# A two-stage graph convolution on one core: norms one group sooner, and one lo part in eight made by VectorE

## What was changed

`LEAD` goes from 3 to 2: the norms of group q - 2 are made in step q, the unit vectors of a group follow three steps after its statistics step instead of four, and the gram step four instead of five. The power buffer has one row less. On VectorE the two `unit_vectors` move from between the Newton steps to the front of the step, the four Newton steps run one behind the other, and `shift` is made for each batch by itself, the first before the second `bn_stats`. ScalarE takes relu, square and hi part of batch 0, then the root, then those of batch 1. TensorE does both sums of squares ahead of both gram steps; before, each sum stood ahead of its own gram step. For batch 0 of every fourth group (groups 4, 8, ... 28; 7 of 64 batches) VectorE leaves the unit vectors in PSUM, in the bank of the broadcast, ScalarE reads the hi part from there, and VectorE and not GpSimd subtracts for the lo part. The fewer zero matmuls at the start, and the loops counted from 0, go with it.

```diff
-    LEAD = 3
+    LEAD = 2
...
+        def on_vector(g, j):
+            return j == 0 and g % 4 == 0 and 0 < g
+        def split_before(g, j):
+            return sum(not on_vector(k, m) for k in range(g + 1) for m in range(G) if (k, m) < (g, j))
...
# GpSimd
-                    if 0 <= i - 4 < NG:
-                        b, k = (q - 4) * G + j, ((i - 4) * G + j) % 4
+                    if 0 <= i - LEAD - 1 < NG and not on_vector(i - LEAD - 1, j):
+                        b, k = (q - LEAD - 1) * G + j, ((i - LEAD - 1) * G + j) % 4
...
# ScalarE
-                    if j == 0:
-                        act.wait_ge(ln_ready, q)
+                    act.wait_ge(ln_ready, (q - 1) * G + j + 1)
...
+                    of = bank[j][:] if on_vector(i - LEAD - 1, j) else wide[:, ((i - LEAD - 1) * G + j) % 4]
+                    nc.scalar.activation(parts[:, b, 0, :], of, ACT.Copy).then_inc(hi_ready, 1)
+                new, old = 0 <= i - 1 < NG, 0 <= i - LEAD - 1 < NG
+                if new:
+                    relu(0)
+                    square(0)
+                if old:
+                    hi_part(0)
+                if i < NG + LEAD:
                     act.wait_ge(power_ready, q + 1)
                     nc.scalar.activation(root[:, i % 2], power[:, q], ACT.Sqrt).then_inc(root_ready, 1)
                 if new:
-                    relu(0)
-                if i < NG + LEAD and not second:
-                    take_root()
-                if new:
-                    square(0)
                     relu(1)
-                if second:
-                    take_root()
-                if old:
-                    hi_part(0)
-                if new:
                     square(1)
                 if old:
                     hi_part(1)
...
# VectorE
+                def split_unit_vectors():
+                    b = (q - LEAD - 1) * G
+                    dve.wait_ge(hi_ready, b + 1)
+                    nc.vector.tensor_tensor(parts[:, b, 1, :], bank[0][:], parts[:, b, 0, :],
+                                            ALU.subtract).then_inc(vector_lo_ready, 1)
...
+                if i >= LEAD + 1:
+                    unit_vectors(0)
+                    unit_vectors(1)
                 if LEAD <= i < NG + LEAD:
                     dve.wait_ge(summed, (q - LEAD + 1) * G)
...
-                if not first and i + 1 < NG:
+                if i > 0 and i + 1 < NG:
                     bn_stats(q + 1, i + 1, 0)
+                if i >= LEAD + 1 and on_vector(i - LEAD - 1, 0):
+                    split_unit_vectors()
                 if live:
                     dve.wait_ge(root_ready, q + 1)
-                    newton[0]()
-                if not first and i + 1 < NG:
+                    for part in newton[:3]:
+                        part()
+                    newton[3]().then_inc(inv_ready, 1)
+                    dve.wait_ge(inv_ready, q + 1)
...
+                if i < NG:
+                    make_shift(0)
+                if i == 0:
+                    make_shift(1)
+                    bn_stats(q + 1, i + 1, 0)
+                if i + 1 < NG:
                     bn_stats(q + 1, i + 1, 1).then_inc(stats_ready, 1)
-                if live:
-                    newton[1]()
-                if i > LEAD + 1:
-                    unit_vectors(0)
-                if live:
-                    newton[2]()
-                if i > LEAD + 1:
-                    unit_vectors(1)
-                if live:
-                    newton[3]().then_inc(inv_ready, 1)
...
+                if 0 < i < NG:
+                    make_shift(1)
...
# TensorE
-                    if i - 4 >= 1:
+                    if i - LEAD - 1 >= 1:
                         pe.wait_ge(wide_ready, b - 1)
+                        if on_vector(i - LEAD - 2, j):
+                            pe.wait_ge(vector_lo_ready, p + (i - LEAD - 2) // 4)
...
                 for j in range(G):
                     if 0 <= i - 2 < NG:
                         sum_squares(j)
-                    if i < 5:
-                        add_zeros(8 if i == 4 and j == 1 else 4 if i == 4 else 3)
-                    if 0 <= i - 5 < NG:
-                        gram_step((q - 5) * G + j, i - 5 == NG - 1 and j == G - 1)
+                    if i < 4:
+                        add_zeros(3 if i == 2 else 4 + 4 * j)
+                for j in range(G):
+                    if 0 <= i - LEAD - 2 < NG:
+                        gram_step((q - LEAD - 2) * G + j, i - LEAD - 2, j, p, i - LEAD - 2 == NG - 1 and j == G - 1)
```

More of the change, by code:

```diff
@@ L199, in adaptive_gcn_block @@
         lo_ready = sem("lo_ready")
+        vector_lo_ready = sem("vector_lo_ready")
         dve_step = sem("dve_step")
@@ L329, in _ @@
                     first_half(q + (i - 5), i)
-            for q in range(33, NG + 4):
+            for q in range(33, NG + LEAD + 1):
                 first_half(q, q)
@@ L380, in hi_part @@
                 def hi_part(j):
-                    b = (q - 4) * G + j
+                    b = (q - LEAD - 1) * G + j
                     act.wait_ge(wide_ready, b + 1)
[L383 to L387, removed]
+                    of = bank[j][:] if on_vector(i - LEAD - 1, j) else wide[:, ((i - LEAD - 1) * G + j) % 4]
[7 more added lines that the diff above has]
+                if i < NG + LEAD:
                     act.wait_ge(power_ready, q + 1)
                     nc.scalar.activation(root[:, i % 2], power[:, q], ACT.Sqrt).then_inc(root_ready, 1)
-                second = i == 1
                 if new:
-                    relu(0)
-                if i < NG + LEAD and not second:
-                    take_root()
-                if new:
-                    square(0)
-                    relu(1)
-                if second:
-                    take_root()
-                if old:
-                    hi_part(0)
-                if new:
+                    relu(1)
                     square(1)
@@ L514, in load_count, with first_half, split_count @@
                 return (q - i % NS) * (16 // NS) + (16 if i % NS else 0)
-            def first_half(q, i):
+            def first_half(q, i, p=None):
                 var_cols = slice(G * NC, NQ)
+                def split_count(g, j):
+                    here = split_before(g, j)
+                    return here if p is None else p * (4 * G - 1) + here
                 newton = rsqrt_newton(power[:, q], root[:, i % 2], first_guess, inv_t, inv[:, i % NS],
@@ L521, in unit_vectors @@
                 def unit_vectors(j):
-                    b, u = (q - 4) * G + j, (i - 4) % NS
+                    b, u = (q - LEAD - 1) * G + j, (i - LEAD - 1) % NS
                     dve.wait_ge(bcast_ready, b + 1)
-                    if i - 4 >= 2:
-                        dve.wait_ge(lo_ready, b - 3)
-                    nc.vector.scalar_tensor_tensor(out=wide[:, (u * G + j) % 4], in0=h_ring[:, u, j], scalar=XN_SCALE,
-                                                   in1=bank[j][:], op0=ALU.mult, op1=ALU.mult).then_inc(wide_ready, 1)
+                    to = wide[:, (u * G + j) % 4]
+                    if on_vector(i - LEAD - 1, j):
+                        to = bank[j][:]
+                    elif i - LEAD - 1 >= 2:
+                        g = i - LEAD - 3
+                        dve.wait_ge(lo_ready, split_count(g, j) + (not on_vector(g, j)))
+                    nc.vector.scalar_tensor_tensor(out=to, in0=h_ring[:, u, j], scalar=XN_SCALE,
+                                                   in1=bank[j][:], op0=ALU.mult, op1=ALU.mult).then_inc(wide_ready, 1)
+                def split_unit_vectors():
[3 more added lines that the diff above has]
+                                            ALU.subtract).then_inc(vector_lo_ready, 1)
                 live = i < NG + LEAD
@@ L541, in first_half @@
                     add_eps.then_inc(power_ready, 1)
-                first, units_first = i == 0, i == LEAD + 1
-                if units_first:
-                    unit_vectors(0)
-                    unit_vectors(1)
-                if not first and i + 1 < NG:
+                if i > 0 and i + 1 < NG:
                     bn_stats(q + 1, i + 1, 0)
+                if i >= LEAD + 1 and on_vector(i - LEAD - 1, 0):
+                    split_unit_vectors()
                 if live:
                     dve.wait_ge(root_ready, q + 1)
-                    newton[0]()
@@ L551, in first_half @@
-                if not first and i + 1 < NG:
-                    bn_stats(q + 1, i + 1, 1).then_inc(stats_ready, 1)
-                if live:
-                    newton[1]()
-                if i > LEAD + 1:
-                    unit_vectors(0)
-                if live:
-                    newton[2]()
-                if i > LEAD + 1:
-                    unit_vectors(1)
-                if live:
-                    newton[3]().then_inc(inv_ready, 1)
-                if not first and i + 1 < NG:
-                    dve.wait_ge(stats_ready, q + 2)
```

(48 more changed lines are left out.)

## The computation

```python
# x: (64, 128, 512) = (B, L, N), adj: (128, 128), bias: (128,)
h = relu((x - mean(x, -1)) / sqrt(var(x, -1) + 1e-5))          # layer norm over N, then relu
xn = transpose(h, (2, 0, 1))                                   # (N, B, L)
x_norm = xn / maximum(norm(xn, axis=-1, keepdims=True), 1e-12) # unit vectors along L
mean_sim = einsum('nbl,mbl->nm', x_norm, x_norm) / B           # 512 x 512
# each row keeps its int(512 * 0.3) = 153 largest entries other than its own
A = where(mask, mean_sim, 0)
deg = A.sum(0)
dinv = where(deg > 0, rsqrt(deg), 0)
An = dinv[:, None] * A * dinv[None, :]
xw = einsum('nbl,lo->nbo', xn, adj)
out = x + transpose(einsum('sd,sbl->dbl', An, xw) + bias, (1, 2, 0))
```

## The kernel as it stood

| what | value |
|---|---|
| time, median of 3 runs (range) | 370.02 us (369.93 to 371.03) |
| the profiled execution's own time | 371.68 us |
| its span in the profile | 369.9 us |
| TensorE busy | 355.8 us (96%) |
| VectorE busy | 244.6 us (66%) |
| ScalarE busy | 239.0 us (65%) |
| GpSimd busy | 214.8 us (58%) |
| share of the chain that ended last: TensorE, DMA, ScalarE, VectorE, issue | 93%, 2%, 2%, 2%, 1% |
| granted TensorE clock, all slices | 9 of 9 tenths |

### Profiler output for the unedited kernel

How to read it: one execution, slowest core, us unless ns; L and a number is a source line. 1 busy time by engine, 2 the same in 40 slices (tenths; PEclk the granted TensorE clock), 3 DMA queues, 4 the chain that set the end, 5 groups by cost and what they waited for, 6 DMA issues and landing times.

```text
span 369.9 us, 11104 instructions
## 1 busy us (share of the span) xinstructions
PE 355.8 (96%) x3290; PEld 235.9 (64%) x3290; DVE 244.6 (66%) x699; ACT 239.0 (65%) x402; POOL 214.8 (58%) x205
## 2 busy tenths in 40 slices
PE   2899999999999999999999999999999999999997
PEld 0478788787888788899997444444444444444444
DVE  5798888887888856799947545454555545455442
ACT  4889998898989893388889544444344443444440
POOL 1689999999999998310303534444453544444330
PEclk9999999999999999999999999999999999999999
DMA  7443433334333106000000366557665676556633
GB/s 227 148 146 116 136 147 114 113 113 144 130 123 113 57 16 214 2 2 4 2 4 2 114 217 191 198 189 227 202 198 190 204 225 197 197 182 220 225 115 113
DMA packets 26594, 50.64 MB, mean 137 GB/s; under 512 B 1744, under 2 KB 2128, under 8 KB 26576
## 3 DMA queue, kind: packets, MB, share of 16 engines
q1 hardware_dynamic: 26576, 50.40, 41.8%
HBM read 33.62 MB, written 16.78 MB: 136 GB/s over the span
## 4 chain that ended last, share of the span: by engine, by line
PE 93%; DMA 2%; ACT 2%; DVE 2%; issue 1%; DVEq 0%
PE gram L1040 11%; PE gram L1041 11%; PE gram L1042 11%; PE gram L937 10%; PE bank L899 8%; PE gram L944 6%; PE gram L942 6%; PE cross L939 4%; PE own_bank L1041 4%; PE own_bank L1042 4%; PE own_bank L1040 4%; DMA x_ring<-in_x_dram 2%; PE bank L971 2%; PE bank L970 2%; PE bank L972 2%; PE small L918 2%
## 5 line engine op out<-in xcount | busy, mean ns | idle before, releaser
L342 POOL TENSOR_TENSOR parts<-wide,parts 128x512 f32 x64 | 74.0, 1159 | 100.7 <-ACT parts L426 100.7
L426 ACT ACTIVATE parts<-wide 128x512 f32 (+1 forms) x64 | 40.5, 633 | 84.4 <-DVE wide L843 84.4
L854 DVE SCALAR_TENSOR_TENSOR h_ring<-gram,out_scale,x_ring 128x512 f32<-128x512 f32 x48 | 36.0, 751 | 63.5 <-PE gram L1042 61.0
L322 POOL TENSOR_TENSOR parts<-wide,parts 128x512 f32 (+1 forms) x64 | 74.5, 1168 | 4.4 <-ACT parts L383 4.4
L937 PE MATMUL gram<-parts 128*128 (+4 forms) x256 | 76.1, 299 | 0.0
L317 POOL TENSOR_TENSOR squares_lo<-squares 128x512 f16<-128x512 f32 x64 | 67.0, 1047 | 10.8 <-ACT squares L377 10.8
L1040 PE MATMUL gram<-an_hi,parts 128*128 128x512 f16 x192 | 72.8, 379 | 0.5 <-ACT parts L422 0.5
L1042 PE MATMUL gram<-an_lo,parts 128*128 128x512 f16 x192 | 72.8, 379 | 0.0
L1041 PE MATMUL gram<-an_hi,parts 128*128 128x512 f16 x192 | 72.8, 379 | 0.0
L939 PE MATMUL cross<-parts 128*128 (+1 forms) x256 | 56.0, 219 | 0.0
L369 ACT ACTIVATE h_ring<-x_ring,shift,inv 128x512 f32<-128x512 f32 x64 | 51.2, 800 | 3.7 <-DVE shift L568 3.7
(11 more groups left out here) (159 smaller groups left out, 697.3 us busy)
## 6 DMA issues: line engine op xcount, KB each, us to landing
x_ring<-in_x_dram SPq DMA_DIRECT2D x63, 512.0 KB, 4.0
out_dram<-h_ring SPq DMA_DIRECT2D x31, 512.0 KB, 3.0
x_ring<-in_x_dram SPq DMA_DIRECT2D x2, 256.0 KB, 2.8
out_dram<-h_ring SPq DMA_DIRECT2D x1, 256.0 KB, 2.0
out_dram<-h_ring SPq DMA_DIRECT2D x2, 128.0 KB, 1.7
w<-in_adj_dram SPq DMA_DIRECT2D x1, 64.0 KB, 5.2
bias_t<-in_L_gnn_bias_dram SPq DMA_DIRECT2D x1, 0.5 KB, 5.9
```

The lines of the kernel that those rows point to most:

```text
L322: nc.gpsimd.tensor_tensor(parts[:, b, 1, :], wide[:, k], parts[:, b, 0, :], ALU.subtract).then_inc(lo_ready, 1)
L342: nc.gpsimd.tensor_tensor(parts[:, b, 1, :], wide[:, k], parts[:, b, 0, :], ALU.subtract).then_inc(xw_lo, 1)
```

## Timing with the edit

The kernel now needs 0.63% more time.

The changed kernel takes 373.59 us in the median of 7 runs (371.99 to 374.15); the kernel before, on the same chips, 371.16 us in 7 runs (369.93 to 371.57). The ratio is 1.0063, 95% interval 1.004 to 1.0086: slower by 0.6%, where faster had been forecast. The traces show only part of this. The profiled execution of the changed kernel took 372.41 us (span 370.6 us), 1.2 us under its median, and that of the kernel before 371.68 us (span 369.9 us), 0.5 us over its median. So of the 2.4 us between the medians the two traces hold 0.7 us, and the other 1.7 us stand in neither.

What follows compares the result with a forecast made beforehand. The prediction took TensorE to bound the kernel, with GpSimd nearly tied: 370.0 us less 3.7 at the start, less 0.3 for GpSimd, plus 1.5 on VectorE gave 367.5 us, range 364.8 to 371.0.

Steps and rivals of the forecast that it cites:

- TensorE bounds the kernel here.: From 30 us on: TensorE busy 29.44 and 29.78 us of 30, GpSimd nearly tied at 30.00, VectorE some 5 us free.
- The first gram step comes 3.5 to 4 us sooner, and this reaches the end.: At the start: one group less of lag brings the first gram step one pipeline step sooner, 3.7 us in the sum.
- Less for GpSimd gives TensorE 0.3 us.: Over the stage: moving 7 of 64 lo parts off GpSimd lets TensorE regain idle time, 0.3 us in the sum.
- VectorE's serial step costs 1.5 us, at most 3.: VectorE's step of 4.1 to 4.4 us may pace the stage, losing 0 to 0.1 us a step over 28 steps.
- The strongest way to the other side: VectorE's step becomes 4.4 us, 5.6 us lost over 28 steps outweigh the 4 us gain: 371.6 us; slower had chance 0.17.

## Review

### Why the prediction was wrong

**Measured.** The change made the kernel 0.6% slower, 371.16 to 373.59 us, where 367.5 us and a range up to 371.0 had been forecast. Of the 2.4 us the traces hold 0.7. In them the start came sooner, and more than that was given back in the steps that follow: in the traces TensorE was 3.2 us ahead at the third broadcast and 0.75 us behind at the last. Four steps took 17.42 us where they had taken 16.92.

**The main cause.** Two limits of nearly the same size, both made by the new order, and each enough to hold the steps near 17.4 us by itself.

1. TensorE's second sum of squares was moved 1.39 us earlier in the step, in front of both gram steps. It needs a remainder that GpSimd makes, and that had been ready 1.1 to 1.45 us before its use; now, in three steps of four, it is done between 0.2 us before and 0.03 us after the moment at which the sum would start, and the sum is up to 0.1 us late. Those steps take 4.21, 4.45 and 4.50 us, where one that is not held takes 4.12 us.
2. VectorE's own instructions, with the one lo part in four steps, fill 17.4 us: with the wait for the remainder gone, four steps still took 17.38 us, and TensorE waited for VectorE's inverses.

The runs show it as a square of four. With both limits, the change itself, 373.6 us; without VectorE's lo parts 373.4 us; without the wait for GpSimd's remainder 371.7 us; without both 368.3 us. The four steps are 17.42, 17.49, 17.38 and 16.95 us. Taking away the wait for the remainder gives 5.1 us where VectorE has no lo parts and 1.9 us where it has; taking away VectorE's lo parts gives 0.2 us where the wait stands and 3.4 us where it doesn't. No single one of them is "the" cause; the pair is, and by the four steps of the loop neither alone gave more than 0.04 us. Over the 29 steps from the third broadcast on, the four kernels took 126.3, 126.9, 124.9 and 123.1 us in their traces, so part of the differences between the medians is the start, which lay between 21.5 and 23.9 us at that broadcast for a reason that no run tells.

**Step by step.**

- *"TensorE bounds the kernel here."* Half right. Without both limits TensorE is back at 4.12 us a step and the time at 368.3 us, 2.9 us under the kernel before. But both there and in the kernel before, GpSimd has no idle time (0.0 us of 80), and in the kernel before TensorE's sequencer (its reader of the program, below) comes to the second gram step 0.03 to 0.04 us after GpSimd's lo part for it is done, in every step of the loop: the pace was GpSimd's as much as TensorE's.
- *"The first gram step comes 3.5 to 4 us sooner, and this reaches the end."* Nearly right: 2.96 us at the first gram matmul, 3.2 us at the third broadcast. It reached the end in the run without both limits (4.0 us at the third broadcast, 3.3 us of span). But it varies: the first gram matmul stood at 18.7 to 21.1 us in the traces of the kernels with a lag of two and full statistics; what sets it within that was not followed up.
- *"Less for GpSimd gives TensorE 0.3 us."* The time shows nothing of it: without the move of the lo parts the kernel took 373.4 us, with it 373.6. GpSimd's free time (2 to 3 us in 30) was spent waiting for ScalarE's squares. What the relief did give is hidden in the return of the loop, some 0.3 us in four steps (below), and about as much was lost beside it. In the run at 368.3 us GpSimd had all the lo parts and was busy 29.96 and 30.00 us of 30.
- *"VectorE's serial step costs 1.5 us, at most 3."* This is the term that failed. Its mechanism was there, its size was 3.9 us over the 29 steps, and it was put on VectorE alone. The estimate of the step, 4.1 to 4.4 us, held the measured 4.36 us, but the cost was put at 0 to 0.1 us a step, and the step had been 4.22 us in the mean: 0.13 us a step were lost. The 5 us in 30 that VectorE had free didn't soak up the lo part (0.59 us in one step of four): the new order had taken most of them, and what is left of the 17.38 us without the lo part is 16.8 us, hardly less than the 16.92 us of the kernel before.
- *What was missing.* TensorE's own reordering was put at nothing without a reason, and alone it holds four steps at 17.49 us. The sum had noted that the total of TensorE's work is nearly unchanged, and not asked when each input of a moved instruction becomes ready. One row pair of the trace before had it: the remainder of the squares ends at 77.82, its use is at 79.15, and the change moves the use by one gram step of 1.39 us.
- *The strongest way to the other side* had been told as VectorE's step at 4.4 us, giving 371.6 us. It had the sign and one of the two causes, and its step of 4.4 us is near the 4.36 us that came out. But it put the whole loss on VectorE, and that the step came out so near without TensorE's hold in it was luck. With what the traces show, 371.2 less 3.2 plus 3.9 is 371.9 us; the other 1.7 us of the 373.6 us stand in no trace.

**Why a hold of 0.05 us costs 0.25 us.** The register instructions, waits and branches of TensorE, which its sequencer works through in the program's order ahead of the array, have records of their own in the trace (PEldq). In two steps of the kernel without VectorE's lo parts, which begin at 58.65 and 62.77 us, its first register instruction for the gram steps stands at 59.4 and 63.9 us:

```profile
L950 PEldq FUSED_REGOPS  x1: 42/42/42, 59.4 to 59.4; - x1
...
L950 PEldq ALU_OP  x1: 32/32/32, 63.9 to 63.9; - x1
```

The first of the two steps took 4.12 us, the second 4.38. The table gives, in us from the start of a step, when the remainder for its second sum was done, when the sequencer came to its work for the gram steps, and how long the step was:

| kernel | remainder done | sequencer at the gram steps | step |
|---|---|---|---|
| without VectorE's lo parts | 0.57 | 0.73 | 4.12 |
| the changed kernel | 0.93 | 1.00 | 4.21 |
| without VectorE's lo parts | 1.07 | 1.14 | 4.38 |
| the changed kernel | 1.14 | 1.22 | 4.45 |
| without VectorE's lo parts and without the wait | 1.28 | 0.73 | 4.12 |

The sequencer doesn't get past the wait: it goes on 0.07 us after the remainder is done, and without the wait at 0.73 us whatever the remainder does. From there to the next broadcast it needs 3.2 us of its own, mostly register work for the gram steps. So what comes just in time for the array comes some 0.3 us too late for the sequencer. The lo parts are no rival for this: in the run without the wait they were done later still (2.28 and 2.40 us into the step, against 2.19 in the held steps), and the steps took 4.12 us.

**The return of TensorE's loop** costs 0.44 us before, 0.45 to 0.5 us in the kernels without VectorE's lo parts, and about 0.15 us in the changed kernel. The branch itself is the same. The changed kernel in its step from 70.69 us, and the kernel without VectorE's lo parts in its step from 71.53 us:

```profile
L973 PEldq COMPARE_BRANCH  x1: 212/212/212, 74.5 to 74.5; - x1
...
L973 PEldq COMPARE_BRANCH  x1: 212/212/212, 75.7 to 75.7; - x1
```

It takes 0.21 us in both, and the next record follows 0.27 and 0.28 us after its start. But the sequencer comes to it 3.79 us into the step in the changed kernel, and 4.05 to 4.13 us in the kernel before and in the two without VectorE's lo parts, where GpSimd's lo part (2.51 us into the step in the kernel before, 1.74 in the changed one) or its remainder had held it. VectorE's lo part, one step earlier, had let GpSimd run ahead. These 0.3 us in four steps, some 2 us over the stage, are part of why taking the lo parts away gave so little while the wait was in place. This is read from the traces; no run changed it alone.

**Left open.** What sets the start, and where the 1.7 us are that the pair of traces doesn't show. The Trainium skill ("Runtime: NRT & Kernel Launch", "Instruction fetch mechanics") says that a taken branch can stall on the fetch of its target; no run here shows whether any of the 0.27 us is a fetch.

### What to carry to other kernels

When instructions of the engine that bounds the kernel are reordered, its sum of work says nothing; write down for each moved instruction how long its last input had been ready, and compare that margin with the distance moved, less the lead that the engine's sequencer needs over the array (some 0.3 us here). A shorter software pipeline spends such margins on every engine at once, so look for the second limit before one is removed: an experiment that undoes one part and moves nothing doesn't clear that part, if another stands at the same height. And a sequencer that runs a little ahead hides its register work and the return of a loop; hold it for a moment and the rest of the step pays.

### What the runs showed of the hardware that was not expected

- A hold of TensorE of 0.03 to 0.05 us made the step 0.26 us longer, with the lost time at later instructions whose inputs had long been there, as the sequencer's 3.2 us of work up to the next broadcast began 0.4 us later (1.14 in place of 0.73 us into the step). The waits view named none of it; TensorE's busy share rose from 29.78 to 29.99 us of 30 while it did 363 matmuls and not 379. Only the starts of the weight loads and the sequencer's own records showed it.
- The branch at the return of TensorE's loop takes 0.21 to 0.22 us of its sequencer in the kernels compared here, but lengthened the step by 0.44 us where the sequencer came to it at 4.06 us into the step, and by about 0.15 us where it came at 3.79 us.
- Four Newton steps one behind the other on tiles of 128x10 take 0.19 to 0.25 us from start to start, with 0.17 to 0.21 us shown as busy, so they fill 0.84 us of VectorE's step (69.37 to 70.21) where in the old order other work stood between them.
